# Products without a reader on TensorE, in attention and around H

## What was changed

A function `keep_busy(n, at_bank)` is added to TensorE's program. It issues n products of the table of ones (128 x 128, bf16) with one mask table (128 x 378, bf16) into a PSUM bank; no instruction reads what they write there. It is called at eight places: 70 products for an image in the middle of the run.

```diff
@@ conv
                 pe.wait_ge(s["hs_copied"], at("hs_copied", i, 1))
+                keep_busy(14, 3)
                 pe.wait_ge(s["h1_gelu"], at("h1_gelu", i, 1))
@@
+            def keep_busy(n, at_bank=5):
+
+                for _ in range(n):
+                    pe.matmul(PSUM[:, at_bank, 0:HH * KS], ONESB[:], MASKB[:, 1, :], start=True, stop=True)
+
@@ attention
                     if b >= 1:
+                        keep_busy(8 if b == 1 else 2)
                         values(2 * b - 2)
                         values(2 * b - 1)
@@
                 pe.wait_ge(s["pT_copied"], at("pT_copied", i, 2 * NB))
                 pe.wait_ge(s["o_normed"], at("o_normed", i, NB))
+                keep_busy(5)
                 for n in range(4):
                     turn_output(n)
+                keep_busy(4)
                 pe.wait_ge(s["oT_copied"], at("oT_copied", i, 4))
                 for tp in (2, 3):
                     output(i, tp)
                 if following:
                     project_states(i + 1)
+                keep_busy(5, 6)
                 turn_tokens(i, 1)
+                keep_busy(6, 6)
                 router(i, 1)
@@ rest
                 yield from empty(2)
+                keep_busy(8, 3)
                 if not last(i):
                     pe.wait_ge(s["gu_ready"], at("gu_ready", i + 1, 2))
```

## The computation

```python
x = x + _L0_conv_ref(_gn(x), ...)        # row and column scans, gated by a small network (H)
t = _to_tokens(x)                        # 1024 tokens of 192 channels
t = t + _L1_attn_ref(_ln_t(t), ...)      # 6 heads, window of 33 tokens, and a class token
t = t + _L1_ffn_ref(_ln_t(t), ...)       # 4 experts of 192 -> 768 -> 192, the best 2 of each token
x = _from_tokens(t, x)
```

## The kernel as it stood

| what | value |
|---|---|
| median of 3 runs | 3686.54 us (3686.5 to 3691.69) |
| the profiled execution's own time | 3682.36 us |
| its span in the trace | 3680.5 us |
| mean granted TensorE clock | 0.857 |
| TensorE busy | 2883.5 us (78%) |
| VectorE, ScalarE, GpSimd busy | 1886.1, 1062.1, 814.9 us (51%, 29%, 22%) |
| the chain that ended last | TensorE 53%, VectorE 19%, ScalarE 3% |
| TensorE's longest waits in total: values for the copy out of PSUM | 130.1 us, 137 times |
| the turning of the exponentials for VectorE's normed output | 70.2 us, 28 times |
| the turning of H for its GELU | 69.9 us, 16 times |

### Its profile

One profiled execution on the slowest core, in us unless ns is written; L12 is line 12 of the kernel. 1 busy time (PEld: TensorE's weight loads), 2 busy tenths in 40 slices (PEclk: granted clock), 3 DMA queues, 4 the chain that ended last, 5 costly groups with the idle time before them and its releaser, 6 DMA issues.

```text
span 3680.5 us, 49214 instructions
## 1 busy us (share of the span) xinstructions
PE 2883.5 (78%) x17571; PEld 2071.1 (56%) x17571; DVE 1886.1 (51%) x5214; ACT 1062.1 (29%) x3287; POOL 814.9 (22%) x656
## 2 busy tenths in 40 slices
PE   0587777888879787887878788887878888797677
PEld 0455555656556465655656565665656565565444
DVE  4563535545554555555555554554555455544444
ACT  0142313232323323232332323232332323233222
POOL 0000111231312223130222213122222313122434
PEclk9697777988979798898979888897978889897889
DMA  3310102231222323122232312222232312223365
GB/s 47 97 66 10 54 13 80 57 78 46 47 76 50 89 53 89 35 55 69 60 79 54 86 53 54 73 42 78 56 85 57 80 44 47 77 50 80 89 160 111
DMA packets 272628, 241.71 MB, mean 66 GB/s; under 512 B 209021, under 2 KB 250495, under 8 KB 261761
## 3 DMA queue, kind: packets, MB, share of 16 engines
q1 hardware_dynamic: 211648, 147.17, 14.9%
q0 software_dynamic: 50880, 52.59, 8.9%
q10 hardware_dynamic: 9856, 38.80, 3.3%
HBM read 133.29 MB, written 73.59 MB: 56 GB/s over the span
## 4 chain that ended last, share of the span: by engine, by line
PE 53%; DVE 19%; another core or an unknown queue 4%; issue 4%; ACT 3%; POOL 1%; SPq 0%; DMA 0%; DVEq 0%; POOLq 0%
PE PSUM L1448 10%; PE PSUM L1425 6%; PE PSUM L1512 5%; PE PSUM L1490 4%; PE PSUM L1466 3%; PE PSUM L1561 3%; DVE NMX L1064 3%; PE PSUM L1434 3%; PE PSUM L1467 3%; PE PSUM L1468 3%; PE PSUM L1388 2%; ACT HF L774 2%; DVE PSPT L1046 2%; PE PSUM L1577 2%
## 5 line engine op out<-in xcount | busy, mean ns | idle before, releaser
L1448 PE MATMUL PSUM<-XT,WB 128*128 128x512 f16 x2010 | 534.9, 399 | 44.9 <-DMA META<-slots 44.9
L803 ACT ACTIVATE PSPT<-PSUM,NMX 94x126 f32<-94x126 f32 x1056 | 367.2, 358 | 661.8 <-DVE NMX L1064 339.9
L679 POOL DMA_INDIRECT out_dram<-Y,META x228 | 360.9, 1583 | 716.6 <-DVE Y L1036 504.1
L1009 DVE TENSOR_SCALAR HHI<-HF 128x512 f16<-128x512 f32 x402 | 174.3, 433 | 644.7 <-ACT HF L774 634.9
L774 ACT ACTIVATE HF<-PSUM,WB 128x512 f32<-128x512 f32 x402 | 276.1, 687 | 746.0 <-PE PSUM L1448 745.7
L1466 PE MATMUL PSUM<-WB,HHI 128*128 128x192 f16 x1608 | 409.1, 254 | 18.9 <-DVE HLO L1012 17.4
L1467 PE MATMUL PSUM<-WB,HHI 128*128 128x192 f16 x1608 | 407.6, 254 | 0.0
L1468 PE MATMUL PSUM<-WB,HLO 128*128 128x192 f16 x1608 | 407.2, 253 | 0.0
L1512 PE MATMUL PSUM<-VW,PSPT 126*94 126x32 f32 x2112 | 262.3, 280 | 166.4 <-DVE PSPT L1046 130.1
L1490 PE MATMUL PSUM<-KBD,QT 128*94 128x378 f32 x704 | 373.8, 620 | 18.8 <-ACT PSPT L803 17.2
L635 POOL TENSOR_TENSOR TR<-TV,MHALF 128x4 f32<-128x4 f32 (+1 forms) x48 | 59.5, 1240 | 1444.3 <-DVE TV L887 1444.3
(11 more groups left out here) (265 smaller groups left out, 4692.9 us busy)
## 6 DMA issues: line engine op xcount, KB each, us to landing
WB<-weights SPq DMA_DIRECT2D x67, 1600.0 KB
XR<-in_x ACTq DMA_DIRECT2D x16, 768.0 KB, 5.2
out_dram<-X ACTq DMA_DIRECT2D x32, 384.0 KB, 2.3
weights<-WB ACTq DMA_DIRECT2D x4, 1600.0 KB, 6.3
GUP<-TGU SPq DMA_DIRECT2D x256, 8.0 KB, 1.8
slots<-XROW,IDX POOLq DMA_INDIRECT x256
out_dram<-Y,META POOLq DMA_INDIRECT x228
HF<-in_w ACTq DMA_DIRECT2D x6, 384.0 KB, 4.8
```

The source lines that it names most:

```text
L679: pool.indirect_dma_start(out[:, :], bass.IndirectOffsetOnAxis(row, 0), Y[:, wslot(i, j), q, :], None, bounds_check=B * T + BS - 1, oob_is ...
L803: e = act.activation(PS[0:QS, n % 2, h, :], PSUM[0:QS, n % 2, h * KS:(h + 1) * KS], ACT.Exp, bias=NMX[:, b, n % 2, h:h + 1], accum_out=DEN ...
L1448: mm = pe.matmul(dst, WB[:, ws, w:w + 128], XT[:, xs, chunk, :], start=(n == 0), stop=(n == 4))
```

## On the chip

Faster: a run takes 2.5% less time than it did.

The changed kernel took 3592.92 us (median of 8 runs, 3586.17 to 3596.99) against 3684.87 us before (8 runs, 3679.45 to 3691.69): a ratio of 0.9749, with a 95% interval of 0.9737 to 0.9761, or 92 us less. The profiled execution took 3606.74 us with a span of 3604.9 us, and so stands 14 us above the median; its span is 75.6 us shorter than the span before. The added products are called fillers from here on; the calls in the diff stand at seven places, not eight.

A forecast was written before the change was run, and what follows sets the result against it. TensorE, busy 78% of the span with 53% of the chain, was taken to carry most; 6, 4, 2 and 1.5 less 1, some 12 us over about 14 images, 165 us, gave 3520, taken as 3540 us (3430 to 3665).

The forecast's parts named there:

- The prediction's mechanism: Waits at the start of attention lower TensorE's clock; 70 added products per image, mostly inside waits, would hold it up.
- the largest term of its sum: Attention blocks two to six: 6 us per image back if the clock holds; VectorE's scheduling and a pause keep the rest.
- 24 products in 10 us against 63 in the next 10 us: In attention: 24 products done at a granted clock of 0.52, 63 in the next stretch at 1.00.
- the prediction's way to slower: Too few fillers, clock falls, each costs 0.32 us in blocks without wait: some 4 us per image, 3745 us; slower: 0.12.
- The end of attention: End of each image's attention: 4 us per image back if the clock holds; 10 us there estimated at half clock.
- the 0.8 us of the fillers behind their wait: Ahead of the turning of the output: only these five added products stand behind their wait, costing 0.8 us outright.
- The rest of the output: The output's rest, after the end of attention: 2 us per image back if the clock holds.
- H at 1.5 us: At the 4.37 us wait for H: 1.5 us per image back; fourteen added products there take 2.2 us.

## Review

### Why the prediction was right about the side, and a third too hopeful about the size

The main cause of the 92 us is TensorE's clock at the end of attention and behind it. At the end of attention the granted clock stays at 1.00 where it had been 0.53, so that the last values, the turning of the output and its projection take 5.2 us in place of 9.1 us; five fillers (the added products that nothing reads) cost 0.8 us of it. Per image of the profiled execution that end got shorter by 2.7 us on average, the way from there to H by 1.2 us, and the way from H to the next image by 1.1 us; the first ten blocks of attention got shorter by 0.0 us. That is 5.05 us in 211.6.

- The prediction's mechanism, that waits lower the clock and that products without a reader keep it up at little cost, was right for the end of attention and what follows it. So was the side and, with 3592.9 us in a range of 3430 to 3665 us, the range. The central value of 3540 us was not: 145 us were forecast and 92 came.
- The step that failed is the largest term of its sum: 6 us an image "in blocks two to six (VectorE's scheduling and a pause near block five keep the rest)". It measured 0.0 us. The prediction had seen the pause and taken it for a fixed piece, so that whatever was saved ahead of it would remain saved. It is not a piece but an end: GpSimd issues 16 scatters, one every 1.28 us, from the moment that VectorE has computed the slots to which the tokens go, and VectorE, which stops on the way, goes on for good about when they are out, 39 and 40 us after the first scores in the image that was read before and after the change. What is saved between those two moments nearly all turns into stopping: the waits of VectorE that the profile puts down to no engine of the core came to 204 us after the change and 175 us before. With the scatters moved behind attention, attention fell from 70.1 to 57.3 us without any filler; with the clock held at 1.00 through the first 20 us by more fillers, VectorE stopped all the same until the scatters were out.
- The scatters may not be the whole reason why that term came to nothing. With them out of the way the fillers made attention no shorter either (57.8 us with them and 57.3 us without, one run each); in that kernel the clock was at 0.83 from 10 to 30 us after the first scores, and whether a full one would pay there stays open.
- The prediction also counted 24 products in 10 us against 63 in the next 10 us as a sign of what half clock costs. The first 2.4 us of that slow stretch were VectorE's pause, in which TensorE waited; the clock is not the whole of the difference.
- In the first blocks the clock did fall, as the prediction's way to slower had it (too few fillers, which then cost time themselves), and the fillers there took TensorE's time; but it was time that the pause took up. Leaving out the 18 fillers of blocks one to six gave 3596.9 us, the same as with them within the intervals (0.9758 and 0.9749).
- The end of attention was forecast at 4 us less the 0.8 us of the fillers behind their wait, and measured 2.7 us on average and 3.2 in the median image (23.57 to 20.42): right, though in three of the twelve images that were read the clock fell in the last block even so.
- The rest of the output was forecast at 2 us and H at 1.5 us; they measured 1.2 and 1.1 us. At H, 2.03 us of the wait of 4.37 us remain behind the fourteen fillers, and in some images the clock falls there still.
- The prediction did not see that the places depend on each other. With the 42 fillers outside the blocks alone the kernel took 3653.9 us, with the 28 in the blocks alone 3636.6 us. Ten of these 28, in blocks seven to eleven, hold the clock up to the end of attention; without them the fillers at the end run at half clock, and the five behind their wait take 1.53 us of the path.

### What to carry to other kernels

A stretch at half clock is worth something only where TensorE's products set its end: look first for an event inside or behind it that comes at a fixed time, here the end of a row of scatters, since nearly all that is saved ahead of that event turns into waiting for it. Fillers belong ahead of a wait that is sure to be longer than they are; when the wait moves, they cost their full length. With 84 more fillers an image in the first blocks, 44 of them stood where there was no longer a wait and ran for 8.2 us, and the kernel took 3735.6 us, longer than with no filler, at the highest mean clock of all (0.920). A share of the chain under "another core or an unknown queue", in a kernel on one core, is worth opening before any stretch ahead of it is tuned.

### What the runs showed of the hardware that had not been expected

While GpSimd issues a row of 16 indirect DMAs, VectorE can stop for 9.4 us, at whatever instruction it has reached (the multiplication by the reciprocal, the maximum or the copy out of PSUM), with the product that it waits for long done; the last stop ends within 3 us of the row's end. What holds it was not found. With the scatters behind attention, VectorE ran 22 instructions beside the first eight of them without such a wait, so the issue of the DMAs alone does not always do it.

VectorE is not the only engine that is held. In the kernel with the most fillers ScalarE stopped too, before exponentials whose maxima were ready (ScalarE's timeline):

```profile
1668.83 0.36 ACT L803 ACTIVATE PSPT<-PSUM,NMX 94x126 f32<-94x126 f32 x1 [10.57 <-remote]
...
1673.75 0.36 ACT L803 ACTIVATE PSPT<-PSUM,NMX 94x126 f32<-94x126 f32 x1 [3.79 <-remote]
```

The maxima for these two were out at 1665.06 and 1667.19, the turning that they also wait for had ended at 1664.79, and both times ScalarE went on 0.06 us after VectorE had (1668.77 and 1673.69). ScalarE's waits of this kind, at this instruction, came to 52.5 us in the kernel before and to 103.2 us after the change; with the scatters moved behind attention there were none. There, with the fillers in place, ScalarE had 78.7 us of them at another instruction, the tanh of the states, which runs beside the moved row. So whatever holds the engines is not in VectorE alone. The page "SBUF — State Buffer" of the Trainium skill (SBUF: two separate sides) describes a pair of ports that VectorE and GpSimd lock against each other for an instruction; no run here shows that this is the cause, and the pause is some ten times as long as one scatter's 0.97 us.
